# Attention with the repeated keys of the last chunk turned into exact zeros instead of being masked in the sums

## What was changed

The ninth chunk's weights of the repeated keys become exact zeros before they are summed. For the softmax, the matrix that spreads the head maxima gets a ninth row, which is 1 at the repeated keys' partitions, and the row of the negated maxima under it holds -29952; the shift of the ninth chunk is a product of its own with nine rows, and the exponential gives zero. For the Cauchy weights, the exponential of the ninth chunk is an instruction of its own with a bias of -29952 at these partitions. With that, VectorE's tree adds all nine chunks (one more addition in each of its two halves), the head sums need one product each instead of two, and GpSimd makes the value blocks in one product. A few small instructions at the start of the stage prepare the bias and the row.

```diff
--- before.py
+++ after.py
@@ -57,6 +57,7 @@
 OUT_ROWS = NP + CAPP
 EPS = 1e-5
 MAGIC = 12582912.0
+MASKED = 29952.0
 
 VEC = {}
 for _name, _n in (("in_b", 4), ("dw0", 2), ("dw1", 2), ("dw2", 2), ("dw_b", 2), ("dt_b", 2), ("b_b", 2),
@@ -1139,12 +1140,14 @@
 
         mx = k.sb(c, "s7_max", [P, L], BF16)
         cm = k.sb(c, "s7_head_max", [P, 2, HG], BF16)
-        nm = k.sb(c, "s7_neg_max", [HG, L], BF16)
+        nm = k.sb(c, "s7_neg_max", [HG + 1, L], BF16)
         lz = k.sb(c, "s7_ln_sums", [P, 2 * L])
         rz = k.sb(c, "s7_inv_sums", [P, 2 * L])
         t2 = k.sb(c, "s7_cauchy_part", [P, L])
-        hsel = k.sb(c, "s7_head_rows", [HG, P], BF16)
-        hself = k.sb(c, "s7_head_rows_f32", [HG, P])
+        hsel = k.sb(c, "s7_head_rows", [HG + 1, P], BF16)
+        hself = k.sb(c, "s7_head_rows_f32", [HG + 1, P])
+        repeated, repeated_ready = k.sb(c, "s7_repeated_key", [P, 1]), k.sem("s7_repeated_key")
+        nm_init = k.sem("s7_nm_init")
         hsum = k.sb(c, "s7_head_sum", [P, 2, P])
         tb = k.sb(c, "s7_tb2", [P, 2])
         tbb = k.sb(c, "s7_tb", [P, 2])
@@ -1189,7 +1192,7 @@
         def _(pool):
             nc.gpsimd.sem_inc(vb_ready, 8)
             pool.wait_ge(const, 32)
-            same_head = hsum[:, 0:1, :].to_broadcast([P, NKC - 1, P])
+            same_head = hsum[:, 0:1, :].to_broadcast([P, NKC, P])
 
             def over_heads(keys):
 
@@ -1213,10 +1216,7 @@
                     pool.wait_ge(v_in[slot], 16 * NV8 * (i + 1))
                 pool.wait_ge(sums, u + 1)
                 cols = slice(P * n, P * n + P)
-                nc.gpsimd.tensor_tensor(vb[:, n, 0:NKC - 1, :], v8[:, slot, 0:NKC - 1, cols], same_head,
-                                        ALU.mult).then_inc(vb_ready, 1)
-                nc.gpsimd.tensor_tensor(vb[:, n, NKC - 1, :], v8[:, slot, NKC - 1, cols], hsum[:, 1, :],
-                                        ALU.mult).then_inc(vb_ready, 1)
+                nc.gpsimd.tensor_tensor(vb[:, n], v8[:, slot, :, cols], same_head, ALU.mult).then_inc(vb_ready, 2)
 
             pipelined(pool, NU, 4, keys, values)
 
@@ -1227,6 +1227,7 @@
             nc.tensor.sem_inc(sums, 2)
             pe.wait_ge(const, 32)
             pe.wait_ge(hsel_ready, 1)
+            pe.wait_ge(nm_init, 1)
 
             def score(i, p):
                 u, n, b = 4 * i + p, p % 2, 2 * i + p // 2
@@ -1263,11 +1264,13 @@
                 u, n = 4 * i + p, p % 2
                 pe.wait_ge(nm_ready, u + 1)
                 pe.wait_ge(abs_ready, u + 1)
-                for r in range(3):
-                    last = nc.tensor.matmul(ps[:, 3 * n + r, 0:KB * L].rearrange("p (j l) -> p j l", j=KB), hsel[:],
-                                            nm[:].rearrange("h (o l) -> h o l", o=1).to_broadcast([HG, KB, L]),
-                                            start=False, stop=True, skip_group_check=True)
-                last.then_inc(shifted, 1)
+                for r, chunks in enumerate((KB, KB, KB - 1)):
+                    nc.tensor.matmul(ps[:, 3 * n + r, 0:chunks * L].rearrange("p (j l) -> p j l", j=chunks), hsel[0:HG, :],
+                                     nm[0:HG].rearrange("h (o l) -> h o l", o=1).to_broadcast([HG, chunks, L]),
+                                     start=False, stop=True, skip_group_check=True)
+
+                nc.tensor.matmul(bank(n, NKC - 1), hsel[:], nm[:], start=False, stop=True,
+                                 skip_group_check=True).then_inc(shifted, 1)
 
             def head_sums(i, p):
 
@@ -1275,9 +1278,7 @@
                 pe.wait_ge(exp_summed, u + 1)
                 pe.wait_ge(cauchy_summed, u + 1)
                 for dst, cols in ((z_p, slice(0, L)), (z_w, slice(L, 2 * L))):
-                    nc.tensor.matmul(dst, hsum[:, 0, :], zs[:, n, cols], start=(dst is z_w), stop=False,
-                                     skip_group_check=True)
-                    last = nc.tensor.matmul(dst, hsum[:, 1, :], pw[:, n, NKC - 1, cols], start=False, stop=True,
+                    last = nc.tensor.matmul(dst, hsum[:, 0, :], zs[:, n, cols], start=(dst is z_w), stop=True,
                                             skip_group_check=True)
                 last.then_inc(sums, 1)
 
@@ -1313,6 +1314,7 @@
             nc.scalar.preload_act_table_set("natural_log_exp_and_others")
             nc.scalar.activation(hsel[:], hself[:], ACT.Copy).then_inc(hsel_ready, 1)
             act.wait_ge(tb1, 2)
+            act.wait_ge(repeated_ready, 2)
 
             def step(new, middle, old):
                 if new:
@@ -1337,7 +1339,9 @@
                     nc.scalar.activation(pw[:, n, :, 0:L].rearrange("p (r j) l -> p r j l", r=3),
                                          banks(n).rearrange("p r (j l) -> p r j l", j=KB), ACT.Exp).then_inc(exp_ready, 1)
                     act.wait_ge(ln_ready, u + 1)
-                    nc.scalar.activation(pw[:, n, :, L:2 * L], w[:], ACT.Exp, scale=-1.0).then_inc(cauchy, 1)
+                    nc.scalar.activation(pw[:, n, NKC - 1, L:2 * L], w[:, NKC - 1, :], ACT.Exp, scale=-1.0, bias=repeated[:])
+                    nc.scalar.activation(pw[:, n, 0:NKC - 1, L:2 * L], w[:, 0:NKC - 1, :], ACT.Exp,
+                                         scale=-1.0).then_inc(cauchy, 1)
 
             overlapped_twice(act, NU, 4, step)
 
@@ -1345,6 +1349,13 @@
         def _(dve):
             at, bt = VEC["t"][0], VEC["beta"][0]
             nc.vector.sem_inc(parts, 3)
+            nc.vector.memset(nm[:], -MASKED).then_inc(nm_init, 1)
+            dve.wait_ge(const, 32)
+
+            nc.vector.tensor_reduce(repeated[:], hsum[:, 1, :], AX.X, ALU.max).then_inc(repeated_ready, 1)
+            dve.wait_ge(repeated_ready, 1)
+            nc.vector.tensor_scalar(repeated[:], repeated[:], MASKED, -MASKED, ALU.mult, ALU.add).then_inc(repeated_ready, 1)
+            dve.wait_ge(nm_init, 1)
             nc.vector.tensor_tensor(tbb[:], k.vecs[:, at:at + 2], k.vecs[:, bt:bt + 2], ALU.mult).then_inc(tb1, 1)
             dve.wait_ge(tb1, 1)
             nc.vector.tensor_tensor(tb[:], tbb[:], tbb[:], ALU.mult).then_inc(tb1, 1)
@@ -1352,12 +1363,14 @@
             def chunk_sums(v, n, half):
 
                 cols = slice(half * L, half * L + L)
-                base, x = 4 * v + 2 * half, s4[:, half]
+                base, x = 6 * v + 3 * half, s4[:, half]
                 nc.vector.tensor_tensor(x, pw[:, n, 0:4, cols], pw[:, n, 4:8, cols], ALU.add).then_inc(halves, 1)
                 dve.wait_ge(halves, base + 1)
                 nc.vector.tensor_tensor(x[:, 0:2], x[:, 0:2], x[:, 2:4], ALU.add).then_inc(halves, 1)
                 dve.wait_ge(halves, base + 2)
-                return nc.vector.tensor_tensor(zs[:, n, cols], x[:, 0], x[:, 1], ALU.add)
+                nc.vector.tensor_tensor(x[:, 0], x[:, 0], x[:, 1], ALU.add).then_inc(halves, 1)
+                dve.wait_ge(halves, base + 3)
+                return nc.vector.tensor_tensor(zs[:, n, cols], x[:, 0], pw[:, n, NKC - 1, cols], ALU.add)
 
             def step(new, middle, old):
                 if new:
@@ -1380,7 +1393,7 @@
                     chunk_sums(v, m, 0).then_inc(exp_summed, 1)
                 if new:
                     dve.wait_ge(t2_ready, u + 1)
-                    nc.vector.tensor_scalar(nm[:], cm_t, -1.0, None, ALU.mult).then_inc(nm_ready, 1)
+                    nc.vector.tensor_scalar(nm[0:HG], cm_t, -1.0, None, ALU.mult).then_inc(nm_ready, 1)
                 if middle:
                     dve.wait_ge(cauchy, v + 2)
                     chunk_sums(v, m, 1).then_inc(cauchy_summed, 1)
@@ -2069,7 +2082,8 @@
 
 
     h = np.arange(P) // DH
-    g["head_rows"] = (np.arange(HG)[:, None] == h[None, :]).astype(np.float32)
+    repeated = (np.arange(P) % DH < DUP)[None, :]
+    g["head_rows"] = np.concatenate([np.arange(HG)[:, None] == h[None, :], repeated]).astype(np.float32)
     same = (h[:, None] == h[None, :]).astype(np.float32)
     g["head_sum"] = np.stack([same, same * (np.arange(P) % DH >= DUP)[:, None].astype(np.float32)], 1)
     rows = lambda v: np.broadcast_to(np.asarray(v, np.float32), (P, len(v)))
```

## What the kernel has to compute

```python
S = einsum("bhnd,bhmd->bhnm", Q, K) / dh ** 0.5
W_tau = softmax(S, axis=-1)
W_sigma = 1.0 / ((1.0 + abs(S) / b_) ** 2 + t_ ** 2)
W_sigma = W_sigma / W_sigma.sum(axis=-1, keepdims=True)
tau, sigma = W_tau @ V, W_sigma @ V
f = 0.5 * tau + 0.5 * sigma
y = f @ Wo.T + bo
```

## Baseline

| | before |
|---|---|
| time, median of 3 | 1263.02 us |
| profiled execution: its own time / its span | 1264.2 / 1262.4 us |
| granted TensorE clock, mean of the span | 0.884 |
| busy: PE, VectorE, ScalarE, GpSimd | 1037.3, 713.6, 572.8, 496.5 us |
| attention, 620 to 780 us: ScalarE waits for the absolute values | 46.9 us in 18 waits |
| the same stretch: GpSimd waits for the head sums | 65.9 us in 17 waits |
| the same stretch: VectorE waits for inverse sums | 17.5 us in 17 waits |
| the same stretch: VectorE waits for scores | 14.9 us in 17 waits |

### Its profile

One profiled execution on the slowest core, in us unless ns is written; L12 is line 12 of the kernel. 1 busy time (PEld: TensorE's weight loads), 2 busy tenths in 40 slices (PEclk: granted clock), 3 DMA queues, 4 the chain that ended last, 5 costly groups with the idle time before them and its releaser, 6 DMA issues. The chain is left out here.

```text
span 1262.4 us, 17951 instructions
## 1 busy us (share of the span) xinstructions
PE 1037.3 (82%) x5451; PEld 800.0 (63%) x5452; DVE 713.6 (57%) x1557; ACT 572.8 (45%) x888; POOL 496.5 (39%) x408
## 2 busy tenths in 40 slices
PE   6959958983677794999999999878439899999996
PEld 2537736662344563777777776545329888988886
DVE  1556874555797433777777777242544554455541
ACT  1337972223676233566566665021405543435441
POOL 7020004431000435456556563010045667666653
PEclk9959988996898896999999999655559999999998
DMA  9300000000000016334543550101231443333422
GB/s 323 133 0 1 0 1 1 0 1 0 1 0 0 26 48 114 44 59 53 75 69 52 66 75 1 38 32 44 77 114 50 103 110 71 82 96 99 106 25 24
DMA packets 49694, 69.79 MB, mean 55 GB/s; under 512 B 10236, under 2 KB 41878, under 8 KB 47222
## 3 DMA queue, kind: packets, MB, share of 16 engines
q1 hardware_dynamic: 39542, 55.03, 18.5%
q0 software_dynamic: 10112, 14.27, 6.8%
HBM read 56.26 MB, written 13.01 MB: 55 GB/s over the span
## 5 line engine op out<-in xcount | busy, mean ns | idle before, releaser
L1248 PE MATMUL ps<-s_exp_and_cauchy,s_value_blocks 128*128 128x282 f32 x576 | 160.9, 417 | 3.3 <-issue 3.3
L1848 ACT ACTIVATE s_hidden<-ps 128x360 f32<-128x360 f32 x128 | 60.4, 472 | 162.0 <-PE ps L1714 149.5
L1216 POOL TENSOR_TENSOR s_value_blocks<-s_values,s_head_sum 128x1024 f32<-128x1024 f32 x32 | 75.6, 2363 | 134.2 <-PE ps L1280 128.6
L1248 PEld LDWEIGHTS ps<-s_exp_and_cauchy,s_value_blocks 128*128 128x128 f32 x576 | 103.9, 193 | 26.2 <-issue 3.9
L1714 PE MATMUL ps<-s_w_high,s_hidden_low 128*120 128x256 f32 x384 | 107.7, 281 | 0.0
L1714 PE MATMUL ps<-s_w_low,s_hidden_high 128*120 128x256 f32 x384 | 107.5, 280 | 0.0
L1714 PE MATMUL ps<-s_w_high,s_hidden_high 128*120 128x256 f32 x384 | 107.4, 280 | 0.0
L1714 PE MATMUL ps<-s_xT_high,expert_w_high 128*128 128x360 f32 x256 | 92.3, 361 | 15.5 <-ACT s_hidden_high L1849 14.2
L1758 POOL TENSOR_TENSOR s_hidden_low<-s_hidden,s_hidden_high 128x360 fp32r<-128x360 f32 x64 | 74.0, 1214 | 64.1 <-ACT s_hidden_high L1849 63.4
L1758 DVE TENSOR_TENSOR s_hidden_low<-s_hidden,s_hidden_high 128x360 fp32r<-128x360 f32 x64 | 55.3, 864 | 71.1 <-ACT s_hidden_high L1849 71.0
L1236 PE MATMUL ps<-qT,s_key_blocks 128*128 (+1 forms) x576 | 83.7, 303 | 9.8 <-POOL s_key_blocks L1207 9.8
(11 more groups left out here) (296 smaller groups left out, 2444.3 us busy)
## 6 DMA issues: line engine op xcount, KB each, us to landing
s_values<-values SPq DMA_DIRECT2D x128, 128.0 KB, 3.8
expert_w<-in_w_dram SPq DMA_DIRECT2D x8, 1024.0 KB, 5.0
s_w<-in_w_dram SPq DMA_DIRECT2D x8, 1024.0 KB, 4.9
patches<-in_patches_dram SPq DMA_DIRECT2D x2, 1536.0 KB, 12.9
values<-s_v SPq DMA_DIRECT2D x6, 384.0 KB, 2.5
token_rows<-s_x SPq DMA_DIRECT2D x6, 384.0 KB, 2.6
out_dram<-H SPq DMA_DIRECT2D x6, 384.0 KB
s_values<-values SPq DMA_DIRECT2D x128, 16.0 KB, 3.8
```

The costliest lines, as they stand in the source:

```text
L1216: nc.gpsimd.tensor_tensor(vb[:, n, 0:NKC - 1, :], v8[:, slot, 0:NKC - 1, cols], same_head, ALU.mult).then_inc(vb_ready, 1)
L1248: nc.tensor.matmul(o_pw, vb[:, n, j, :], pw[:, n, j, :], start=(j == 0), stop=(j == NKC - 1), skip_group_check=True)
L1848: nc.scalar.activation(hid[:, r % RING, :], ps[:, 2 + r % 2, 0:HC], ACT.Silu)
```

## Measured

New time over old: 1.0606, so slower.

The changed kernel takes 1338.94 us (median, 1337.02 to 1341.68) against 1262.47 us for the kernel before in the same comparison: a ratio of 1.0606 (95% interval 1.0585 to 1.0627). The prediction was 1260.5 us. The profiled span grew from 1262.4 to 1339.7 us, and it grew in attention: the 32 maxima start over 290 us before (484.9 to 774.6) and over 366 us after (483.5 to 849.3).

A forecast was written before the change was run, and what follows sets the result against it. Attention was taken as bound by TensorE's loop over VectorE; -0.08 us a step, or -2.6 us in 32, against 0.4 us of new set-up, gave 1260.5 us, range 1254 to 1267.

The forecast's parts named there:

- What bounds the stage: Attention, 32 steps of 9.18 us: TensorE's order closed by a loop over VectorE's maximum, first tree and negation.
- The terms on the loop: Attention, each step: later negation, fewer head-sum products and split shift, 0.34 - 0.47 + 0.05 = -0.08 us.
- the addition ahead of the negation: First chunk tree on VectorE: a fourth, dependent add moves the negation back by about 0.34 us a step.
- two head-sum products: TensorE's head sums: two of four fp32 products dropped, giving back about 0.47 us a step.
- the fourth shift product: TensorE's shift: the same 1269 columns in four products instead of three, estimated at 0.05 us more a step.
- The step that failed: Second tree on VectorE: grows 0.34 us but off the loop, so nothing was added to the step for it.
- The slack: VectorE's waits around the second tree: 1.01 us behind it for inverse sums, 0.86 us ahead of the maximum.
- Slower because the negation comes later: Follow-up rival, first tree's fourth addition alone: most of the loss stays, over 1300 us; no chance given.
- Slower by the masking: Follow-up rival, masking alone: GpSimd's longer product or the split instructions cost the time, over 1290 us; no chance given.
- My own strongest case for slower: Head sums give back only 0.24 us, fourth shift costs 0.15: 0.25 us longer steps, about 1271 us; slower by over 0.5%: 0.15.

## Afterwards

### Why the prediction was wrong

The main cause: VectorE's tree additions (two inputs in SBUF) and GpSimd's block products don't run side by side, and the change pushed the end of the second tree past the moment when GpSimd starts. In attention additions of 0.31 us then last 2.0 to 2.8 us; such an addition is called held here. With GpSimd's value product made to wait for that tree, and the change otherwise whole, the kernel took 1259.1 us instead of 1338.9: 0.9967 of the kernel before.

- *What bounds the stage.* Said: a loop from the scores over VectorE's maximum, first tree and negation back to TensorE. Right as long as nothing is held (9.18 us a step). In the kernel after, the loop ran through the second tree and the outputs' wait for VectorE's last addition of the step, which it had not done before.
- *The terms on the loop.* Said: 0.34 us for the addition ahead of the negation, 0.47 us back from two head-sum products, 0.05 us for the fourth shift product, -0.08 us in all. With the masking of the change but both trees and head sums as before, most steps were 9.19 us, so the shift's term is 0.01 us and not 0.05. With the fourth addition in the first tree alone and one product fewer, most were 9.29 us, 0.10 us more, as 0.34 less 0.24 gives. With the whole change and GpSimd's value product waiting for the second tree, many were 9.05 us, 0.14 us less than with the masking alone, where 0.34 less 0.47 gives 0.13 less; others were up to 9.32 us, and the mean was 9.13 against 9.21 before the change, 0.09 us less. So the -0.08 us came out nearly right, with a shift term that was too large, for a kernel in which GpSimd keeps out of the way.
- *The step that failed.* Said: the second tree grows by 0.34 us but lies off the loop, with 1.01 us of waiting behind it and 0.86 us ahead of the maximum; GpSimd waits 3.9 us a step; so this growth was put at nothing. The slack was real, but I weighed it against the addition's usual 0.31 us. I did not look at what GpSimd did at that moment. Before the change the last addition of the tree started 0.18 us ahead of GpSimd's value product (716.24 and 716.42 us). The change moves the tree's end back by a second 0.34 us, and by sparing two products it lets the head sums, which release GpSimd, end sooner after the negation: GpSimd's product started 1.58 us behind the negation's start before (in most steps), and 1.17 to 1.37 us behind it in the steps with two held additions. Both moves go the same way, and the lead was 0.18 us.
- *How large it was.* In the kernel after, 15 of the 31 steps from maximum to maximum had both last additions held, for 4.6 to 5.2 us together, 9 had one of them held, and five without a held one came right behind a step with two. With GpSimd's key product made to wait for the second tree, so that only the value product could hold an addition, every steady step had one hold and took 10.28 us, and the kernel took 1293.7 us: 34.6 us more than the 1259.1 us without a collision. A second hold in a row, and what follows it, makes the other 45.2 us up to 1338.9. The trace of the kernel after shows how they arise. The 15 steps with two holds took 12.17 us in the mean, 45.7 us over as many steps of 9.13 us, nearly all of it at a granted clock of 1.00. The other 14 steps behind the early ones took 11.50 us in the mean, 33.3 us over. In 13 of these 14, each right behind a step with two holds, TensorE had stood without a product for 3.0 to 3.6 us and then ran at the lower of its two clocks (a granted clock of 0.5, 1.2 of 2.4 GHz) for 3.4 or 6.8 us; eight weight loads took 3.31 us instead of 1.73. Five of the 13 had no held addition and still took 10.80 to 12.01 us; the other eight had one and took 11.14 to 12.11 us, against the 10.28 us that a step with one hold took at full clock. Such a step also began late, and no run kept the clock up with the rest unchanged, so the clock's own share stays open. And the half clock isn't needed for the loss: twice it stayed at 1.00 behind a step with two holds, and the next step had two holds again and took 11.84 and 12.03 us.
- *The rivals.* Slower because the negation comes later: no, with that addition alone the kernel took 1265.0 us (ratio 1.0013). Slower by the masking: no, 1263.5 us (1.0002). And the collision needs no part of the change: the kernel before, with only GpSimd's value product started some 1 us earlier, had an addition of 0.45 us held for 2.54 and took 1272.4 us (one run, where I had expected 1310 or more). My own strongest case for slower, 1271 us, spoke of products that hide and a costlier shift; neither was seen.

The Trainium skill has this on the page "SBUF — State Buffer", section "Who interferes with whom" and the page's summary of rules for kernel authors: a VectorE instruction with two SBUF inputs contends with a GpSimd instruction that reads SBUF, and the second to be issued fully blocks until the first ends. This case's traces agree: the addition that came 0.03 us behind the product took 2.78 us and ended 0.17 us after it, one that came 0.01 us ahead took 0.31 us. The section also says that with at most one SBUF input, and outside its two-port modes, VectorE doesn't contend; the trace agrees there too, as VectorE's products with a PSUM input took 0.30 us each while GpSimd's product ran.

### What to carry to other kernels

Before an instruction is added on VectorE in idle time, look at what GpSimd does in that stretch: if both of an addition's inputs are in SBUF and it starts behind one of GpSimd's products, it costs the rest of that product, not its own duration. Where a timeline shows VectorE's SBUF additions fitting just between GpSimd's products, that gap is a resource with an edge; here the lead was 0.18 us, and one wait that starts GpSimd after the additions was worth more than its early start (1259.1 instead of 1338.9 us). And slack in a step absorbs a part of one such hold: a hold of some 2.4 us over the addition's own time cost 1.1 us a step where every steady step had one (10.28 us for 9.13), and with the fourth addition in the second tree alone 15 holds went with 13.7 us (one run). Two in a row made it 12.17 us a step.

### What the runs showed of the hardware that I had not expected

- Which of the two is held is decided by the start order, within hundredths of a microsecond. Additions that started 0.01 to 0.45 us behind GpSimd's value product took 2.3 to 2.8 us, those that started 0.01 to 0.2 us ahead of it their usual time, in every steady step of these kernels; in the kernel after, 0.03 us behind gave 2.78 us and 0.01 us ahead 0.31 us.
- GpSimd's next product, queued right behind the first, can catch the next addition as well: 2.03 us for an addition that started 0.25 us after the key product.
- Behind two held additions in a row TensorE, without a product for 3.0 to 3.6 us, mostly ran on at half its clock (0.51 over the next 3.5 us, in the step shown), and in 2 of 15 cases at 1.00; after some 1.3 us without one, step after step, it stayed at 1.00. So a stall of VectorE can cost a second time, in a step that has none.
- GpSimd is held as well: its small key product of 0.41 to 0.47 us took 1.01 to 1.19 us where VectorE's first addition of a tree (0.72 us, not held) started within 0.14 us behind it (the kernel in which the value product waits for the tree). That product starts on record while the one before it is still running, so for such a product the recorded start doesn't tell which of the two comes first.
- The kernel before already had one such hold, in an early step: an addition of 0.72 us took 1.97 us. That step took 12.08 us, and 10.64 us in the kernel in which the value product waits for the tree and nothing in it is held.
